# Causal attention beside a gated FFN: score and value products down to 128 columns wide, and new orders of issue

### Which function is being tuned?

```python
qkv = einsum('bsh,oh->bso', xn, w_qkv)          # 16 query heads, 4 key/value heads, D = 128
q, k = rope(layernorm(q, qn_g, qn_b)), rope(layernorm(k, kn_g, kn_b))
k, v = repeat(k, 4, axis=1), repeat(v, 4, axis=1)
scores = einsum('bhqd,bhkd->bhqk', q, k) / sqrt(128.0)
scores = where(triu(ones((s, s)), k=1), -inf, scores)   # causal
attn = einsum('bhqk,bhkd->bhqd', softmax(scores), v)
s = einsum('bsd,od->bso', attn, w_o)
g = silu(qlinear(silu(qlinear(xn, gate)) * qlinear(xn, up), down))   # hidden 1408, int weights
x = x + s * g
```

### Which lines change?

Step S loses its rounding: a part of 128 columns is multiplied as 128 and not as 256. `first_col` is no longer held to two tiles, so for the last block of keys of a diagonal square steps T and PV, and the two splits of ScalarE and VectorE, act on 128 columns and not on 256, and the transpose of zeros goes. The tables of order of all five engines are new.

```diff
@@ -601,49 +601,49 @@
 
 
 PE_ORDER = order("""
-T0.0 T0.1 PV7.7< S1.1 qkv6 S1.2 PV0.0 T0.2 T0.3 S1.3 qkv7 PV0.1 S2.0 PV0.2 T1.0 T1.1 S2.1 S2.2 PV0.3 out4< S2.3
-PV1.0 S3.0 PV1.1 turn4 T1.2 T1.3 out5< S3.1 S3.2 T2.0 PV1.2 S3.3 out6< PV1.3 T2.1 turn5 T2.2 turn6 out7< qkv0>
-PV2.0 S4.0 PV2.1 T2.3 turn7 T3.0 PV2.2 S4.1 PV2.3 S4.2 T3.1 T3.2 S4.3 qkv1> S5.0 PV3.0 PV3.1 T3.3 T4.0 qkv2>
-PV3.2 PV3.3 T4.1 T4.2 S5.1 PV4.0 PV4.1 T4.3 T4.4 S5.2 qkv3> PV4.2 PV4.3 PV4.4 T4.5 T4.6 S5.3 PV4.5 T4.7 S6.0
-S6.1 out0 PV4.6 S6.2 PV4.7 T5.0 T5.1 out1 T5.2 S6.3 PV5.0 PV5.1 PV5.2 T5.3 turn0> T5.4 out2 T5.5 turn1> PV5.3
-PV5.4 T5.6 T5.7 PV5.5 S7.0 S7.1 PV5.6 T6.0 T6.1 PV5.7 out3 T6.2 PV6.0 PV6.1 S7.2 turn2> T6.3 T6.4 PV6.2 S7.3
-T6.5 PV6.3 T6.6 S0.0> PV6.4 PV6.5 T6.7 T7.0 PV6.6 S0.1> PV6.7 T7.1 T7.2 turn3> PV7.0 PV7.1 T7.3 PV7.2 S0.2> T7.4
-T7.5 S0.3> PV7.3 PV7.4 T7.6 T7.7 qkv4> qkv5> PV7.5 PV7.6 S1.0>
+T0.0 T0.1 S1.3 PV7.7< qkv6 PV0.0 T0.2 T0.3 S2.0 PV0.1 qkv7 S2.1 PV0.2 PV0.3 T1.0 T1.1 out4< S2.2 S2.3 out5< S3.0
+PV1.0 T1.2 T1.3 S3.1 out6< PV1.1 S3.2 turn4 T2.0 turn5 out7< S3.3 PV1.2 PV1.3 T2.1 T2.2 turn6 qkv0> PV2.0 PV2.1
+S4.0 T2.3 T3.0 turn7 PV2.2 qkv1> S4.1 PV2.3 T3.1 T3.2 S4.2 PV3.0 S4.3 T3.3 PV3.1 S5.0 PV3.2 PV3.3 S5.1 T4.0 T4.1
+S5.2 qkv2> PV4.0 T4.2 T4.3 S5.3 qkv3> PV4.1 PV4.2 T4.4 T4.5 out0 PV4.3 PV4.4 T4.6 T4.7 PV4.5 S6.0 S6.1 PV4.6
+PV4.7 S6.2 turn0> T5.0 T5.1 out1 S6.3 PV5.0 turn1> T5.2 T5.3 PV5.1 out2 PV5.2 T5.4 T5.5 PV5.3 S7.0 PV5.4 T5.6
+T5.7 PV5.5 S7.1 T6.0 PV5.6 S7.2 PV5.7 T6.1 T6.2 turn2> out3 PV6.0 PV6.1 T6.3 T6.4 PV6.2 S7.3 turn3> T6.5 PV6.3
+T6.6 PV6.4 PV6.5 S0.0> S0.1> T6.7 T7.0 PV6.6 S0.2> PV6.7 T7.1 S0.3> T7.2 PV7.0 PV7.1 T7.3 T7.4 PV7.2 S1.0> S1.1>
+T7.5 PV7.3 PV7.4 T7.6 T7.7 PV7.5 S1.2> qkv4> qkv5> PV7.6
 """)
 
 
 ACT_ORDER = order("""
-qkv5 T0.0 S1.0 T0.1 norm4 qkv6 norm5 S1.1 T0.2 S1.2 S1.3 T0.3 a7< qkv7 T1.0 T1.1 S2.0 norm6 S2.1 S2.2 turn4 T1.2
-T1.3 S2.3 T2.0 norm7 S3.0 S3.1 S3.2 T2.1 turn5 T2.2 turn6 S3.3 a0 qkv0> T2.3 turn7 T3.0 S4.0 a1 S4.1 S4.2 T3.1
-T3.2 S4.3 qkv1> norm0> T3.3 T4.0 a2 qkv2> T4.1 S5.0 T4.2 T4.3 T4.4 a3 qkv3> T4.5 norm1> S5.1 T4.6 S5.2 S5.3 T4.7
-S6.0 norm2> T5.0 T5.1 norm3> T5.2 T5.3 T5.4 S6.1 turn0> T5.5 turn1> T5.6 T5.7 S6.2 S6.3 T6.0 T6.1 S7.0 a4 T6.2
-turn2> T6.3 T6.4 S7.1 S7.2 T6.5 T6.6 S7.3 T6.7 T7.0 a5 T7.1 T7.2 turn3> T7.3 S0.0> T7.4 T7.5 S0.1> S0.2> T7.6
-T7.7 a6 qkv4> S0.3>
+qkv6 T0.2 S1.2 a7< S1.3 S2.0 T0.3 norm5 qkv7 T1.0 S2.1 T1.1 norm6 S2.2 T1.2 S2.3 T1.3 norm7 turn4 T2.0 turn5 a0
+S3.0 T2.1 S3.1 T2.2 turn6 S3.2 qkv0> S3.3 a1 T2.3 T3.0 turn7 qkv1> T3.1 T3.2 a2 S4.0 S4.1 T3.3 S4.2 S4.3 norm0>
+T4.0 T4.1 S5.0 a3 qkv2> T4.2 T4.3 norm1> S5.1 S5.2 qkv3> T4.4 S5.3 T4.5 norm2> T4.6 T4.7 turn0> norm3> T5.0 T5.1
+S6.0 turn1> T5.2 S6.1 T5.3 T5.4 T5.5 S6.2 S6.3 T5.6 T5.7 T6.0 T6.1 T6.2 turn2> S7.0 a4 S7.1 T6.3 T6.4 S7.2 a5
+T6.5 turn3> T6.6 S7.3 T6.7 T7.0 T7.1 T7.2 S0.0> T7.3 T7.4 T7.5 S0.1> a6 S0.2> S0.3> qkv4> S1.0> T7.6 T7.7 S1.1>
+qkv5> T0.0> norm4> T0.1>
 """)
 
 
 DVE_ORDER = order("""
-S1.2 qkv6 stats6 S1.3 scale5 T0.2 rope4 nbias6 T0.3 S2.0 qkv7 stats7 T1.0 S2.1 T1.1 a0 S2.2 out4< S2.3 scale6
-rope5 T1.2 S3.0 turn4 nbias7 out5< S3.1 S3.2 T1.3 T2.0 S3.3 rope6 out6< scale7 turn5 T2.1 a1 turn6 rope7 T2.2
-qkv0> S4.0 T2.3 turn7 T3.0 S4.1 S4.2 stats0> a2 S4.3 T3.1 nbias0> qkv1> T3.2 out7< S5.0 T3.3 T4.0 stats1>
-scale0> a3 T4.1 qkv2> T4.2 S5.1 stats2> T4.3 T4.4 rope0> S5.2 nbias1> stats3> T4.5 qkv3> nbias2> S5.3 T4.6 S6.0
-scale1> S6.1 nbias3> T4.7 out0 a4 S6.2 T5.0 scale2> T5.1 T5.2 out1 rope1> S6.3 T5.3 turn0> T5.4 T5.5 turn1>
-scale3> T5.6 T5.7 out2 S7.0 T6.0 T6.1 a5 S7.1 rope2> T6.2 S7.2 turn2> T6.3 T6.4 S7.3 T6.5 T6.6 rope3> T6.7 T7.0
-S0.0> a6 T7.1 S0.1> T7.2 turn3> T7.3 T7.4 T7.5 S0.2> S0.3> out3 T7.6 stats4> qkv4> T7.7 nbias4> S1.0> qkv5>
-stats5> T0.0> a7 S1.1> T0.1> scale4> nbias5>
+qkv6 S2.0 stats6 T0.2 rope4 T0.3 scale5 a0 S2.1 T1.0 nbias6 qkv7 T1.1 out4< S2.2 stats7 S2.3 scale6 out5< rope5
+nbias7 S3.0 S3.1 T1.2 T1.3 out6< S3.2 scale7 turn4 rope6 T2.0 turn5 S3.3 a1 T2.1 T2.2 turn6 rope7 qkv0> S4.0
+stats0> T2.3 T3.0 turn7 nbias0> qkv1> a2 S4.1 T3.1 T3.2 S4.2 S4.3 T3.3 S5.0 a3 S5.1 stats1> T4.0 T4.1 scale0>
+S5.2 nbias1> out7< qkv2> T4.2 stats2> T4.3 S5.3 scale1> rope0> nbias2> qkv3> stats3> T4.4 T4.5 out0 T4.6 T4.7
+scale2> S6.0 S6.1 rope1> nbias3> turn0> S6.2 a4 T5.0 T5.1 out1 S6.3 T5.2 scale3> T5.3 rope2> T5.4 T5.5 turn1>
+S7.0 T5.6 T5.7 out2 T6.0 S7.1 a5 T6.1 T6.2 rope3> S7.2 out3 turn2> T6.3 T6.4 S7.3 T6.5 turn3> T6.6 S0.0> T6.7
+S0.1> T7.0 a6 T7.1 T7.2 S0.2> S0.3> T7.3 T7.4 T7.5 S1.0> S1.1> S1.2> stats4> T7.6 T7.7 qkv4> nbias4> qkv5>
+stats5> T0.0> scale4> a7 S1.3> T0.1> nbias5>
 """)
 
 
 POOL_ORDER = order("""
-a7< shift5 stats7 sums1 shift6 sums2 shift7 a0 sums3 a1 stats0> sums4 shift0> stats1> a2 stats2> a3 stats3>
-sums5 shift1> shift2> sums6 a4 shift3> sums7 a5 a6 stats4> sums0> stats5> shift4> stats6>
+stats6 shift5 stats7 shift6 sums2 shift7 a0 sums3 a1 stats0> sums4 a2 stats1> shift0> stats2> a3 shift1> stats3>
+sums5 shift2> sums6 shift3> a4 sums7 a5 a6 stats4> sums0> stats5> shift4> sums1> a7
 """)
 
 
 SP_ORDER = order("""
-w5> spread1 x1> store5< row2 wo0 x2> spread2 row3 load7< spread3 store6< wo1 wo2 x3> store7< wo3 load0 row4
-load1 spread4 row5 store0 x4> load2 spread5 store1 store2 load3 x5> row6 spread6 row7 spread7 load4 store3 x6>
-load5 row0> x7> spread0> x0>> w0>> w1>> w2>> row1> store4 w3>> load6 w4>>
+load6< w3> w4> w5> spread1 x1> row2 wo0 spread2 store5< row3 x2> spread3 wo1 x3> load7< wo2 store6< wo3 row4 x4>
+store7< load0 store0 spread4 load1 store1 load2 row5 load3 spread5 store2 row6 store3 spread6 x5> load4 row7
+spread7 x6> load5 x7> row0> x0>> spread0> row1> w0>> w1>> store4 w2>>
 """)
 
 
@@ -701,7 +701,6 @@
         woT = sb("woT", [P, 2, REP, DIM], F32R)
 
         mask = rotated[:, 0:P]
-        zeros = hide[:, 0:2 * P].bitcast(F32)
 
         s_ps = ctx.enter_context(nc.psum_tensor("s_ps", [P, 2, S], F32))
         t_ps = ctx.enter_context(nc.psum_tensor("t_ps", [P, 2, QT * P], F32))
@@ -808,7 +807,7 @@
         def first_col(u, j):
 
             r = j - QT * (u // REP)
-            return min(max(r, 0), 2) * P
+            return max(r, 0) * P
 
         def k_place(it, n, part):
 
@@ -1154,7 +1153,7 @@
                     h, half, i = u % REP, u // REP, QT * (u // REP) + t
                     if h == 0 and t % 2 == 0:
                         pe.wait_ge(qklo_done, tile_count(it, HALF * half + t + 1) + 1)
-                    wide = cols(t, u) if cols(t, u) % 512 == 384 else -(-cols(t, u) // 256) * 256
+                    wide = cols(t, u)
                     for part in range(half + 1):
                         c1 = min(wide - part * HALF * P, HALF * P)
                         for n, (qp, kp) in enumerate(((0, 0), (0, 1), (1, 0))):
@@ -1172,9 +1171,7 @@
                     if k >= 2:
                         pe.wait_ge(ptlo_done, k - 1)
                     for t in range(first_col(u, j) // P, QT):
-                        seen = j <= QT * (u // REP) + t
-                        src = weights(u, t, j * P, (j + 1) * P) if seen else zeros
-                        last = pe.transpose(t_ps[:, k % 2, t * P:(t + 1) * P], src, ident[:, :])
+                        last = pe.transpose(t_ps[:, k % 2, t * P:(t + 1) * P], weights(u, t, j * P, (j + 1) * P), ident[:, :])
                     last.then_inc(pt_turned, 1)
                 if kind == "PV":
                     u, j = a
```

### Where does the old version spend its time?

The page is one execution under the profiler, slowest core; times in us unless marked ns, Lnnn a source line. Parts: engine busy times, 40 slices in busy tenths (PEclk is TensorE's granted clock), DMA queues, the critical chain, the costliest instruction groups (busy, mean ns, idle before and its releaser), DMA issues.

```text
span 1402.7 us, 21334 instructions
## 1 busy us (share of the span) xinstructions
PE 1334.5 (95%) x7334; PEld 1142.5 (81%) x7334; DVE 1019.7 (73%) x2571; ACT 790.9 (56%) x1764; POOL 561.8 (40%) x601
## 2 busy tenths in 40 slices
PE   5999999985899999999999999999999999999996
PEld 4877888864788888888888888788888888888884
DVE  6836453145878787878878798987788878887864
ACT  5734443243656666666566666656666665665741
POOL 1223222243644455354526443553454354436311
PEclk9999999996999999999999999999999999999999
DMA  7558774400531252145205413641252135202323
GB/s 231 168 208 295 276 264 165 113 31 0 151 98 46 62 151 83 38 106 157 62 16 148 154 61 107 179 144 38 68 151 76 46 95 156 75 16 46 113 68 105
DMA packets 117454, 160.17 MB, mean 114 GB/s; under 512 B 18528, under 2 KB 68192, under 8 KB 116832
## 3 DMA queue, kind: packets, MB, share of 16 engines
q1 hardware_dynamic: 117344, 158.77, 36.9%
HBM read 120.86 MB, written 37.88 MB: 113 GB/s over the span
## 4 chain that ended last, share of the span: by engine, by line
PE 83%; DVE 11%; ACT 2%; issue 2%; POOL 1%; DMA 1%; SPq 0%; POOLq 0%; DVEq 0%; ACTq 0%
PE s_ps L1162 13%; PE a_ps L1188 13%; PE s_ps L1142 12%; PE gu L520 12%; PE y_ps L1203 10%; PE t_ps L1177 8%; PE s_ps L1143 6%; PE y L535 5%; PE s_ps L1150 2%; DVE heads L1065 1%; DVE pbuf L1079 1%; DVE heads L1059 1%; DVE pT L1086 1%; DVE heads L1064 1%; DVE lb L1093 1%
## 5 line engine op out<-in xcount | busy, mean ns | idle before, releaser
L1003 ACT CAST pT<-t_ps 128x512 fp32r<-128x512 f32 (+2 forms) x384 | 181.5, 499 | 171.2 <-PE t_ps L1177 168.3
L1086 DVE TENSOR_TENSOR pT<-t_ps,pT 128x512 fp32r<-128x512 f32 (+2 forms) x384 | 214.1, 573 | 45.9 <-ACT pT L1003 45.8
L1142 PE MATMUL s_ps<-wT,xt 128*128 128x512 f32 x672 | 240.3, 399 | 1.5 <-DVE k_high L1072 1.5
L1079 DVE CUSTOM_DVE_ANT_0 pbuf<-s_ps,hide 128x256 f32<-128x256 f32 (+7 forms) x256 | 191.0, 751 | 43.3 <-PE s_ps L1162 31.6
L991 ACT ACTIVATE pbuf<-pbuf,least 128x256 f32<-128x256 f32 (+7 forms) x256 | 199.6, 783 | 27.4 <-DVE least L1079 26.4
L1162 PE MATMUL s_ps<-k_low,q 128*128 128x512 f32 (+2 forms) x768 | 202.2, 374 | 9.5 <-DVE least L1079 5.0
L1203 PE MATMUL y_ps<-woT,aT 128*128 128x512 f32 x768 | 191.2, 398 | 6.3 <-POOL aT L956 3.9
L1188 PE MATMUL a_ps<-pT,v_low 128*128 128x512 f32 (+2 forms) x768 | 188.3, 366 | 1.5 <-DVE lb L1093 0.9
L1143 PE MATMUL s_ps<-wT,xt 128*128 128x256 f32 x672 | 188.8, 281 | 0.0
L956 POOL TENSOR_TENSOR aT<-lb,aT 128x512 fp32r<-128x512 f32 x64 | 101.9, 1593 | 177.1 <-ACT aT L1011 168.7
L1177 PE MATMUL t_ps<-ident,pbuf 128*128 128x128 f32 x1152 | 170.8, 273 | 0.4 <-DVE pT L1086 0.3
(11 more groups left out here) (118 smaller groups left out, 2277.3 us busy)
## 6 DMA issues: line engine op xcount, KB each, us to landing
xt<-xT_scratch SPq DMA_DIRECT2D x56, 512.0 KB, 4.6
wT<-wqkvT_scratch SPq DMA_DIRECT2D x48, 512.0 KB, 6.4
lb<-l_scratch SPq DMA_DIRECT2D x64, 256.0 KB, 4.1
woT<-woT_scratch SPq DMA_DIRECT2D x32, 512.0 KB, 5.5
wqkvT_scratch<-stage SPq DMA_DIRECT2D x24, 512.0 KB, 3.4
xT_scratch<-xT SPq DMA_DIRECT2D x4, 2048.0 KB, 7.1
woT_scratch<-stage SPq DMA_DIRECT2D x16, 512.0 KB, 3.0
raw<-in_wqkv SPq DMA_DIRECT2D x24, 256.0 KB, 4.1
```

What stands on the lines that cost most here:

```text
L1003: act.copy(pT[:, k % PT_RING, 0, c:], t_ps[:, k % 2, c:]).then_inc(pthi_done, 1)
L1079: dve.tensor_tensor_reduce(weights(u, t, 0, cols(t, u)), s_ps[:, slot, 0:cols(t, u)], hide[:, NST * P - cols(t, u):], 1.0, HIDDEN, ALU.add ...
L1086: dve.tensor_tensor(pT[:, k % PT_RING, 1, c:], t_ps[:, k % 2, c:], pT[:, k % PT_RING, 0, c:], ALU.subtract).then_inc(ptlo_done, 1)
L1142: pe.matmul(s_ps[:, slot, 0:REP * D], lhs, wT[:, wp, c, 0:REP * D], start=first, stop=final)
```

### How long did it take before?

| | before |
| --- | --- |
| time, median of 3 | 1403.76 us (1403.59 to 1404.26) |
| profiled execution, its own time | 1404.47 us |
| its span in the trace | 1402.7 us |
| TensorE matmul busy | 1334.5 us, 95% |
| VectorE busy | 1019.7 us, 73% |
| ScalarE busy | 790.9 us, 56% |
| GpSimd busy | 561.8 us, 40% |
| TensorE in the chain of waits that ended last | 83% |
| mean granted TensorE clock | 0.985 |

### What did the forecast say?

The prediction took TensorE to bound the attention stage; about 6.5 us from 64 transposes of zeros and 4 us from 384 narrowed matmuls were summed to 10 us, giving 1394 us, with a range from 1374 to 1407.

### What happened to the run time?

The kernel now needs 1.3% less time.

The kernel after takes 1386.39 us (median of 4 runs, 1385.91 to 1388.35) beside 1404.01 us of the kernel before (4 runs by now). The ratio is 0.9873, 95% interval 0.9856 to 0.9890: 17.6 us faster. In the profiled executions the span fell from 1402.7 to 1384.5 us, 18.2 us.

What follows compares the result with a forecast made beforehand.

Steps and rivals of the forecast that it cites:

- 64 transposes: TensorE, attention stage: leaving out the 64 transposes of zeros, at 0.10 us each, saves about 6.5 us.
- TensorE bounds the attention stage, so what leaves its queue leaves the time: Attention stage: TensorE is busy 169.47 of 170 us, so work removed from its queue shortens the time nearly one for one.
- The floor of a narrow matmul: S and PV on TensorE: load and matmul together take at least 0.10 us; 384 narrowed matmuls save 4 us, 6 at most.
- the splits: Attention stage: the narrower splits of ScalarE and VectorE are worth nothing by themselves.
- A cost in proportion to columns: Rival, S and PV matmuls: without a floor each drops to 0.06 us; gain 30 us with the transposes, or 1374 us.
- A quarter of the rate under 256 columns: Rival, narrow fp32r matmuls: 0.24 us instead of 0.12, costing 46 us against 6.5 saved, near 1443 us; slower overall 0.24.
- The new orders can't win much in the body, and I give them nothing either way: Attention body: only 0.5 us of 170 is idle, so the new order tables were counted as no gain or loss.

### Why was the prediction near, and where it was wrong?

I forecast 1394 us, 10 us faster than before, within 1374 to 1407; the measured time is 1386.4 us, 17.6 us faster. Direction and range held. The forecast was made of work taken off TensorE alone: 64 transposes and the shorter half of 384 matmuls, 10 us. That sum was right for a kernel whose tables of order fit it. The new tables, to which I gave nothing, brought most of the rest.

- **Main cause.** Two parts. The old kernel with the new tables alone took 1397.2 us, 6.7 us faster (ratio 0.9952, 0.9939 to 0.9966); from there the new widths, transposes and all, bring 10.8 us more, to 1386.4. The parts aren't independent: the new widths with the old tables alone are only 6.6 us faster (1397.8 us, 0.9953, 0.9937 to 0.9968). The two alone make some 4 us less than the 17.6, a difference hardly beyond the noise of the times, but the traces show it too. Over the six middle passes of eight the narrow steps shorten the walk of the old tables by 790.7 - 786.5 = 4.2 us and that of the new ones by 789.6 - 782.5 = 7.1 us.
- **TensorE bounds the attention stage, so what leaves its queue leaves the time: right with the new tables, 60% right with the old.** It was busy 169.5 of 170 us before and 169.2 of 170 after. With the 64 transposes of zeros alone put back into the kernel after, the time rose by 5.8 us; 64 at 0.109 us each are 7.0 us. I had said 6.5, from a row of seven transposes alone, which leaves out that the group behind it starts 0.08 us late. But with the old tables 4.2 of 7.1 us came through over six passes.
- **The floor of a narrow matmul: right in size.** I took the 0.10 us of a 128-column transpose as the floor for a 128-column matmul with weights of its own, and counted 4 us for 384 of them, 6 at most. With the new tables the narrow matmuls and the narrower splits of ScalarE and VectorE, without the transposes, brought 5.0 us by the times (1397.2 to 1392.2, with some 3 us of noise) and 2.4 us over six passes; the splits, which I held to be worth nothing, were not tried by themselves. Exact width for the scores alone (192 matmuls from 256 to 128 columns) made the old kernel 1.8 us faster (0.6 to 3.1). Both are about 0.01 us a matmul. With 64 columns in place of 128 in two of every three, an ordinary pass stayed at 129.0 to 129.1 us. A group of three narrow matmuls and the 512-column group behind it take 1.02 us at 128 columns, 1.01 at 64 and 1.05 at 256. The Trainium skill, in "TensorE: Matmul & The Clock Gate", section "LDWEIGHTS (loading the stationary operand)", puts the load of weights at their columns divided by 1.2 in ns, whatever the number of rows is; for 128 columns that is 107 ns, an estimate by that formula. The spacings in the traces lie near it, 0.109 us for a transpose and 0.11 us for a narrow matmul, but the loads' own records are longer (140 to 192 ns on average). That the load is the floor is the likeliest reading, and no run here changed the weights alone.
- **The rivals: neither came.** A cost in proportion to columns would have given 23 us from the matmuls. A quarter of the rate under 256 columns, a factor that I took from no row of the trace, would have made them 0.24 us each; a row of three took 0.28 us in all.
- **"The new orders can't win much in the body, and I give them nothing either way": the step that failed.** I looked at one full stretch of 170 us, saw 0.5 us of idle time, and spoke for the whole stage. In the opening, from the first products of the stage to the second pass, there was more: TensorE waits for norm and rope (the rotation) of the first token tiles, 10.6 and 5.5 us at a time. The new tables bring the norm of the second tile forward on VectorE, ahead of the products and statistics of the fourth, and all four turns (the transposes of the rotated heads) come before the first scores. The two long waits become 6.4 and 4.9 us, though two short ones grow (1.0 and 0.9 us become 2.6 and 2.3), and all waits up to the products of tiles 4 and 5 fall from 20.9 to 18.0 us. With the old order put back in this opening alone, the kernel after took 1392.2 us, 5.8 us more, and 3.2 us more of waits in its trace. The rows for it were in reach: the page's slice from 316 to 351 us with TensorE at 5 tenths and the clock at 6, and 21.9 us of idle time of TensorE ahead of the turns, 16.1 of it in two waits. In the body the first half of the sentence held only for the wide steps, and as a balance (1.1 us over six passes: 1.0 won in each of four, 2.8 lost in the two at a batch's end). For the narrow steps it failed as well: there the new tables win 786.5 - 782.5 = 4.0 us. So a stretch with 0.5 us of idle time in 170 still had more than that to give. The likeliest reading is that busy time in the trace is made of overlapping durations, which cover a start that comes late; which late starts the new tables save was not shown.
- **What is left.** Step by step the chain closes: new tables 6.7 us, narrow matmuls and splits 5.0, transposes of zeros 5.8. Of the tables' share the opening is shown (3.6 us less with the old widths, with 1.8 us more work in it). Some 2.5 us more are at the end of the kernel (4.3 us less in the last stretch with the new tables and the old widths, 1.8 of it work moved out). Which moved step brings them was not tried, and the steps of this chain are each known to some 3 us.

### What carries over to other kernels?

When an engine is full, work taken out of its queue is paid nearly in full, if the order of issue fits the new durations; with the old tables it was 4.2 us of 7.1. And cost it per pair of neighbours: what a short matmul seems to save, the next one can pay back. Under 256 columns an fp32r matmul with weights of its own saved 0.01 us of 0.12, so narrowing it is worth little; a whole instruction left out was worth its 0.1 us. And when a change carries a new order of issue, look at the first and last pass by themselves, and measure each stage from a mark of its own: with the wide steps the six steady passes gave 1 us and the opening, where the pipeline fills, 3.6 us with 1.8 us more work in it.

### What did the runs show of the hardware?

- A matmul of 128 or of 64 columns with its own 128x128 weights holds TensorE for about 0.11 us at full clock, against 0.118 for 256 columns and 0.23 for 512; part of it appears only as a later start of the next matmul (a 512-column group behind a narrow one takes 0.74 to 0.76 us and not 0.70).
- There is no penalty for fp32r under 256 columns here: three matmuls of 128 columns and the 512-column group behind them take 1.02 us, three of 256 columns and theirs 1.05 us.
- In the opening the granted clock lies partly at the low level, 1.2 GHz in place of 2.4: five transposes that take 0.74 us at 311 us in the kernel before take 1.30 us at 322 us, after a wait of 10.6 us. Over 305 to 349 us the clock is 0.69 of full speed in the kernels with the old order there, and 0.77, 0.73, 0.73 and 0.69 in four with the new order, whose longest waits are 6.4, 5.9, 5.9 and 6.4 us. In one of these the transposes take 1.30 us already at 312 us, after 2.6 us of waiting, so the longest wait alone doesn't say when the clock falls.
- Removing work without new orders returned 4.2 us of about 7 (6 x 1.2) over six passes, although VectorE, the next engine, was busy for only 137.4 of 170 us in the stretch shown before and for 146.2 in the fullest one looked at (786 to 956 us). With fixed tables on five engines many small delays, each of 0.05 to 0.3 us, take part of the gain back.
